# Attention maxima over up to 1024 keys in two neighbouring PSUM banks, and three banks instead of four for the exponentials' scores

## The edit

A maximum tile covers up to 1024 keys in a tile of two banks; it is filled by two sets of four matmuls of up to 512 columns and read by one reduce. Two such tiles (four banks) stand where three of one bank stood, and the exponentials' ring goes from four banks to three. The plan that weaves tiles and units is computed from the new list of tiles (8 instead of 16 in a step of the first attention, 24 instead of 40 in a head of the second), with `TURN_LAG` as before.

```diff
--- before.py
+++ after.py
@@ -72,13 +72,14 @@
         for c in range(NC):
             for j in range(TPC):
                 keys = (c * TPC + j + 1) * P if causal else T
-                for part, key0 in enumerate(range(0, keys, CH)):
-                    tiles.append((h * NC + c, j, part, key0, min(CH, keys - key0)))
+                for part, key0 in enumerate(range(0, keys, MAX_KEYS)):
+                    tiles.append((h * NC + c, j, part, key0, min(MAX_KEYS, keys - key0)))
     return tiles
 
 
-MAX_SLOTS = 3
-EXP_SLOTS = 4
+MAX_SLOTS = 2
+MAX_KEYS = 2 * CH
+EXP_SLOTS = 3
 PROB_SLOTS = 3
 STACKS = 3
 PV_LAG = 4
@@ -156,7 +157,7 @@
         QS, KS = sb("QS", [P, STACKS, T], BF16), sb("KS", [P, STACKS, T], BF16)
         v_head = sb("v_head", [P, 2, NT, VW], F32)
         probs = sb("probs", [P, PROB_SLOTS, TPC, CH], F32)
-        part_max = sb("part_max", [P, 2, TPC, T // CH], F32)
+        part_max = sb("part_max", [P, 2, TPC, T // MAX_KEYS], F32)
         neg_max = sb("neg_max", [P, 2, TPC], F32)
         m_rest = sb("m_rest", [P, TPC], F32)
         m_cols = sb("m_cols", [P, 2, PARTS, TPC], BF16)
@@ -166,7 +167,7 @@
         lower = sb("lower", [P // 2, CH], F32)
         none = sb("none", [P, VW], BF16)
 
-        ps_max = [ctx.enter_context(nc.psum_tensor(f"{name}_ps_max{s}", [P, CH], F32)) for s in range(MAX_SLOTS)]
+        ps_max = [ctx.enter_context(nc.psum_tensor(f"{name}_ps_max{s}", [P, MAX_KEYS], F32)) for s in range(MAX_SLOTS)]
         ps_exp = [ctx.enter_context(nc.psum_tensor(f"{name}_ps_exp{s}", [P, CH], F32)) for s in range(EXP_SLOTS)]
         ps_out = ctx.enter_context(nc.psum_tensor(f"{name}_ps_out", [P, CH], F32))
 
@@ -310,9 +311,12 @@
                     pe.wait_ge(max_taken, k - MAX_SLOTS + 1)
                 out = ps_max[k % MAX_SLOTS]
                 masked = causal and key0 + n == (i + 1) * P
-                for r in quarters:
-                    mm = nc.tensor.matmul(out[r, 0:n], QS[0:ROWS, s, i * P + r.start:i * P + r.stop],
-                                          KS[0:ROWS, s, key0:key0 + n], start=True, stop=not masked)
+                for bank in range(0, n, CH):
+                    width = min(CH, n - bank)
+                    for r in quarters:
+                        mm = nc.tensor.matmul(out[r, bank:bank + width], QS[0:ROWS, s, i * P + r.start:i * P + r.stop],
+                                              KS[0:ROWS, s, key0 + bank:key0 + bank + width],
+                                              start=True, stop=not masked or bank + width < n)
                 if masked:
                     for r in quarters:
                         mm = nc.tensor.matmul(out[r, n - P:n], mem.ident_bf[:, r], mem.hide_later_keys[:, :],
```

## What the kernel has to compute

```python
# layer 0, T = 2048 tokens, H = 16 heads of HD = 8
scores = einsum('bhqd,bhkd->bhqk', q, k) / SCALING
att = softmax(scores, axis=-1)
out = einsum('bhal,bhlv->bhav', att, v)
...
# layer 1, the same size, causal
scores = einsum('bqhd,bkhd->bhqk', q, k) * SCALE + causal_bias
attn = softmax(scores, axis=-1)
out = einsum('bhqk,bkhd->bqhd', attn, v)
```

## Where the time went without the edit

| | before |
|---|---|
| median of 3 runs | 1786.27 us (1783.18 to 1790.97) |
| profiled execution | 1788.63 us, span 1786.8 us |
| PE busy | 1595.0 us (89%) |
| VectorE (DVE) busy | 1396.4 us (78%) |
| ScalarE (ACT) busy | 1253.8 us (70%) |
| GpSimd (POOL) busy | 851.6 us (48%) |
| 300 to 500 us, in the first attention: PE, DVE, ACT busy | 200.00, 190.72, 171.40 us |
| 1500 to 1600 us, in the second: PE, DVE, ACT busy | 96.54, 84.61, 79.92 us |

### Profiler output for the unedited kernel

One profiled execution on the slowest core, in us unless ns is written; L12 is line 12 of the kernel. 1 busy time (PEld: TensorE's weight loads), 2 busy tenths in 40 slices (PEclk: granted clock), 3 DMA queues, 4 the chain that ended last, 5 costly groups with the idle time before them and its releaser, 6 DMA issues. The chain is left out here.

```text
span 1786.8 us, 57692 instructions
## 1 busy us (share of the span) xinstructions
PE 1595.0 (89%) x23272; PEld 1010.1 (57%) x23272; DVE 1396.4 (78%) x2796; ACT 1253.8 (70%) x2835; POOL 851.6 (48%) x1326
## 2 busy tenths in 40 slices
PE   3599999999999999968996699674899999999888
PEld 2166566666666666556774477542455555555452
DVE  6589999999999999548874688545788888888444
ACT  3178888888888888738992599632578778778731
POOL 2024444444444444447862578311366766766710
PEclk9599999999999999989998999896799999999988
DMA  2100220000000000001110011102010000000000
GB/s 81 50 17 22 75 66 29 19 16 18 20 20 19 16 16 2 2 1 28 41 38 4 7 35 42 26 0 95 20 38 28 26 30 27 20 30 17 3 1 24
DMA packets 32638, 47.66 MB, mean 27 GB/s; under 512 B 13168, under 2 KB 20834, under 8 KB 32372
## 3 DMA queue, kind: packets, MB, share of 16 engines
q1 hardware_dynamic: 32372, 43.97, 8.0%
HBM read 27.04 MB, written 7.34 MB: 19 GB/s over the span
## 5 line engine op out<-in xcount | busy, mean ns | idle before, releaser
L426 DVE TENSOR_REDUCE mix_part_max<-mix_ps_max 128x1 f32<-128x512 f32 (+3 forms) x1664 | 985.4, 653 | 136.2 <-PE mix_ps_max L314 94.4
L401 ACT ACTIVATE mix_probs<-mix_ps_exp 128x512 f32<-128x512 f32 (+3 forms) x1664 | 829.8, 578 | 172.2 <-PE mix_ps_exp L342 125.5
L314 PE MATMUL mix_ps_max<-mix_KS,mix_QS 72*32 72x512 bf16 (+2 forms) x6656 | 713.2, 380 | 34.3 <-DMA mix_KS<-k_parts 31.1
L342 PE MATMUL mix_ps_exp<-mix_QS,mix_KS 75*32 75x512 bf16 (+3 forms) x6656 | 708.9, 373 | 17.3 <-DMA mix_QS<-mix_m_rows 16.5
L368 PE MATMUL mix_ps_out<-mix_probs,mix_v_head 128*32 128x512 f32 (+4 forms) x3584 | 446.1, 544 | 1.2 <-ACT mix_probs L401 0.9
L314 PEld LDWEIGHTS mix_ps_max<-mix_KS,mix_QS 72*32 72x32 bf16 x6656 | 265.5, 97 | 258.5 <-DVE mix_part_max L426 114.8
L342 PEld LDWEIGHTS mix_ps_exp<-mix_QS,mix_KS 75*32 75x32 bf16 x6656 | 290.4, 99 | 163.9 <-issue 85.0
L245 POOL CAST mix_m_cols<-mix_neg_max 128x4 bf16<-128x4 f32 x128 | 23.8, 186 | 506.6 <-DVE mix_neg_max L432 504.4
L368 PEld LDWEIGHTS mix_ps_out<-mix_probs,mix_v_head 128*32 128x32 f32 x3584 | 173.6, 112 | 25.2 <-issue 3.7
L264 POOL TENSOR_TENSOR mix_halves<-mix_outs,mix_lower 64x512 f32<-64x512 f32 x128 | 163.3, 1276 | 10.2
L268 POOL TENSOR_TENSOR heads_out<-mix_halves,mix_lower 32x512 f32<-32x512 f32 x128 | 163.1, 1274 | 10.2
(11 more groups left out here) (212 smaller groups left out, 1968.5 us busy)
## 6 DMA issues: line engine op xcount, KB each, us to landing
mix_QS<-q_parts SPq DMA_DIRECT2D x96, 96.0 KB
mix_KS<-k_parts SPq DMA_DIRECT2D x96, 96.0 KB
local_v_shift<-local_v SPq DMA_DIRECT2D x62, 128.0 KB, 2.2
mix_QS<-mix_m_rows SPq DMA_DIRECT2D x384, 1.0 KB
q_parts<-proj_parts SPq DMA_DIRECT2D x6, 512.0 KB, 2.8
k_parts<-proj_parts SPq DMA_DIRECT2D x6, 512.0 KB, 2.9
wqkv<-in_wqkv SPq DMA_DIRECT2D x2, 768.0 KB
rot_cos<-in_rotary SPq DMA_DIRECT2D x2, 512.0 KB
```

Source lines behind the costliest of these rows:

```text
L314: mm = nc.tensor.matmul(out[r, 0:n], QS[0:ROWS, s, i * P + r.start:i * P + r.stop], KS[0:ROWS, s, key0:key0 + n], start=True, stop=not masked)
L342: mm = nc.tensor.matmul(out[r, 0:n], KS[0:KROWS, s, kb * P + r.start:kb * P + r.stop], QS[0:KROWS, s, c * CH + first * P:(c + 1) * CH], st ...
L401: nc.scalar.activation(probs[:, b % PROB_SLOTS, j, first * P:CH], ps_exp[unit_at[u] % EXP_SLOTS][:, 0:(TPC - first) * P], ACT.Exp, scale=S ...
L426: nc.vector.tensor_reduce(part_max[:, g % 2, j, part:part + 1], ps_max[k % MAX_SLOTS][:, 0:n], AX.X, ALU.max).then_inc(max_taken, 1)
```

## Forecast, written ahead of the run

TensorE was taken as the limit in the first attention, VectorE close behind. Turn 13, ramps -3, GpSimd waits -8, VectorE waits -2, smaller ring in the second attention +8 gave +8 us: 1794 us, range 1770 to 1816.

## Measured

New time over old: 1.0404, so slower.

The changed kernel took 1862.69 us (median of 4 runs, 1861.62 to 1864.65) against 1786.78 us for the kernel before (now a median of 4 runs): a ratio of 1.0404, 95% interval 1.0364 to 1.0444. It is slower by 76 us, where 1794 us, with a range up to 1816 us, had been forecast.

What follows compares the result with a forecast made beforehand.

Steps and rivals of the forecast that it cites:

- TensorE sets the pace and VectorE's relief is off the path: First attention: TensorE is the limit at 2.61 us between product groups, VectorE close behind at 2.49; its savings mostly off path.
- The turn's wait for a bank: First attention: the unit behind the turn waits for the second exponential, about 0.2 us in each of 64 steps, 13 us.
- The second attention was forecast to gain 2 us: Second attention: 8 us saved on GpSimd waits and 2 on VectorE waits, against 8 us added by the smaller exponential ring.
- The wait for GpSimd: Second attention: the turn, later behind its maxima, saves perhaps 8 of the 12 to 14 us TensorE waits for GpSimd.
- The ring's cost in the second attention: Second attention: three exponential banks add perhaps 8 us to the 9.7 us of waits for exponentials.
- VectorE's saving: Both attentions: fewer reduces at roughly 0.1 us fixed cost each give VectorE about 50 and 25 us back, mostly off path.
- The ramps: The two ramps, where maxima run ahead alone, save 3 us on the path.
- The strongest way to the other side: ScalarE keeps ahead of three banks, first attention stays at 2.61 us, second loses GpSimd and VectorE waits: 1770 us; faster 0.24.

## Afterwards

### Why the prediction was wrong

**The main cause.** The kernel is slower mainly because TensorE, which sets the pace in both attentions, now waits for banks of PSUM that are not yet free. The two attentions lost 73.1 us. The first lost 41 of them, to three exponential banks together with the new order: with order and ring as changed and the maxima in four single banks read 512 keys at a time it took 721.3 us (changed kernel 721.0, before 680.3), while the ring of three alone, in the old order, left it at 679.7 us. The second lost 32 us, 22 of them to the maxima's two slots of two banks and their wide reduces: in the same run with four single banks it took 444.6 us (changed 466.8, before 434.4). Its other 10 us come from order and ring together; they lie in its first and its last head, as told below. How much of the first attention's 41 us the new order would cost with enough banks for all is not known: with four exponential banks and three single banks of maxima it took 703.4 us, with more waiting for the maxima's banks (240.6 us of weight loads over both attentions, 114.8 before).

**That TensorE sets the pace and VectorE's relief is off the path** was right. In the first attention the groups of four units between two sets of value products, 2.61 us long, went to 2.67 us, and to 3.16 us where the turn is (the small product that transposes a step's maxima and takes a bank of the exponentials), while VectorE's waits grew.

**The turn's wait for a bank** was found in the right place, between the third and fourth unit of a group, but mis-sized: 0.2 us a step, 13 us, against 0.55 us more in that group. The prediction counted from the first fill of maxima behind the products and had TensorE at the unit behind the turn at 1.6 us and the second exponential done at 1.8. In the trace that fill begins at 505.80 us, and the exponential's bank is free at 507.87: at 2.07 us. The fills came as counted; the reader was later. ScalarE starts 0.50 us after the first of its two units begins to fill, at 506.23 us, and then takes 0.52 + 0.61 us for the two, which is 1.6 us from the start of the fill. With the turn moved to the head of its group, the first attention came back by 32.3 us, from 721.0 to 688.7; a step went from 11.18 to 10.75 us, which is 27 us in 64 steps, and the rest is at the attention's ends. A second part was not foreseen: in each other group too the fourth unit meets the ring of three. Its weight load waits 0.39 us for the first exponential, and the three plain groups of a step take 8.02 us in place of 7.90. A whole step, from one group of products to the fifth, went from 515.96 - 505.44 = 10.52 us to 510.77 - 499.59 = 11.18 us, which is 42 us in 64 steps.

**The second attention was forecast to gain 2 us and lost 32.** This is the step that failed outright. The prediction took it that a VectorE with less to do would keep TensorE waiting less, and no term of its sum stood for the maxima's coarser slots. But TensorE waits for a free slot, not for VectorE's busy share: VectorE's maxima in both attentions fell from 985.4 to 949.0 us, and TensorE's wait for them in the second rose from 0.7 to 24.1 us. One such place in the changed kernel's timeline:

```profile
1504.58 0.60 PE L317 MATMUL mix_ps_max<-mix_KS,mix_QS 72*32 72x512 bf16 x8
...
1505.23 0.28 PE L317 MATMUL mix_ps_max<-mix_KS,mix_QS 72*32 72x256 bf16 x4
...
1505.23 1.56 DVE L430 TENSOR_REDUCE mix_part_max<-mix_ps_max 128x1 f32<-128x1024 f32 x2 [0.68 <-PE mix_ps_max L317]
...
1506.51 0.61 PE L317 MATMUL mix_ps_max<-mix_KS,mix_QS 72*32 72x512 bf16 x8 [0.51 <-DVE mix_part_max L430]
```

A full tile and a short one of 256 keys hold both slots, the short one with a bank unused. The next fill waits until the reduce of 1024 is over. In four single banks one would still be free, and another would come free half-way. With the two slots kept but each bank read by its own reduce, the second attention was 460.9 us: 16.3 us of the 22.2 are the slots, 5.9 the wide reduce. The Trainium skill (Perfetto Trace Analysis, Optimization Strategy) says that a gap which keeps coming back on the engine that should be saturated can mean too little PSUM for the next tile; the trace agrees, by that 0.51 us and by the 0.39 to 0.41 us of weight-load waits for exponentials in the first attention.

**The second attention's other 10 us** lie at its ends, and the prediction had no term for them. In the kernel with four single banks of maxima, order and ring as changed, the first of the 16 heads took 48.7 us (before 37.6, changed 47.8) and the last 27.7 (23.9, 27.9), while the fourteen between them took 368.2 us, less than the 372.9 before. In the changed kernel's first head TensorE waited 11.2 us for the turned maxima's transfers, in place of 6.4, and the mean granted clock was 0.73 of full speed in place of 0.81. So the later turn does cost time there, though not in the first attention (7.8 us of waits for these transfers in place of 6.9). With the turn 4 items earlier the changed kernel's first head took 44.9 us and its last 23.5. How much of the first head's loss is the lower clock was not separated.

**The wait for GpSimd** was forecast to shrink, and did: 13.9 us before, not in the list after. It did not shorten the changed kernel, since the waits for slots came in its place. In the new order with four exponential banks and single banks of maxima, where they did not, the fourteen middle heads were 7.0 us shorter than before, which fits the 8 us forecast.

**The ring's cost in the second attention**, 8 us forecast, was of the right size: 14.1 us in the old order alone, and 444.6 - 437.9 = 6.7 us in the new one (there a bank went from the exponentials to the maxima at the same time).

**VectorE's saving** was put at 75 us and was 36 us: a wide reduce takes 1.19 us of busy time against 2 x 0.62, so a dropped reduce saves 0.05 us and not 0.1. The Trainium skill (VectorE: DVE Perf Modes, The TRN2 errata) gives a read from PSUM 120 cycles plus one for each element at 0.96 GHz, by which two of 512 and one of 1024 are an estimated 0.12 us apart. As lengths of single instructions the trace roughly agrees (2 x 684 - 1221 = 147 ns); in a row of reduces much of that is hidden by overlap already, and the busy time decides. None of it was on the path.

**The ramps**, the stretches at an attention's start and end where maxima or units run alone, were to give 3 us. The first exponential starts at 82.4 us against 82.5, and what the first attention takes beyond 64 of its steps went from 680.3 - 64 x 10.52 = 7.0 to 721.0 - 64 x 11.18 = 5.5 us; the second attention's ends grew instead.

**The strongest way to the other side**, 1770 us, asked for a ScalarE that stays ahead of three banks; in the first attention it does so only in the old order, and even there the whole took 1804.2 us.

### What to carry to other kernels

When a ring of PSUM banks is cut or its tiles made larger, don't count busy time; write down, for each fill in TensorE's order, when the bank it needs comes free: start of fill, delay until the reader starts, the readers ahead, its own length. An order that bunches fills, and a small odd job that takes a slot of the ring (here the turn), ask for a bank more than the even order; where the bank can't be had, move the odd job to where the ring is empty, which was worth 32 us here for one constant. Tiles of unlike size belong in slots of the smallest unit, since a short tile in a large slot wastes what the ring is short of; where every tile was full, in the first attention, the two large slots cost nothing beside four single banks (721.5 us against 721.3, with the exponentials' ring as the limit). And look at the first and the last round apart from the rest: an order that was faster in the middle lost 15 us at the ends.

### What the runs showed of the hardware

One reduce of 1024 keys freed its banks later than two of 512, though it is less work (1.19 us of busy time against 2 x 0.62). In the timeline of the kernel with four single banks of maxima (order and ring as changed) the pair filled from 504.38 us is followed by its reduces from 504.82 us on, 0.44 us later, since the first needs only the first bank; the wide one of the changed kernel, filled from 500.45 us, starts at 501.11, 0.66 us later, and ends at 502.34. Two narrow ones with nothing behind them took 1.29 us in that kernel, so a pair is read 0.44 + 1.29 = 1.73 us after its fill begins, against 1.89 us for the wide one. That fits the second attention's heads with wide and narrow reduces in the same two slots, 27.91 and 27.55 us.

The kernel with four single banks, the pair and then two reduces with nothing behind them:

```profile
504.38 0.61 PE L325 MATMUL mix_ps_max<-mix_KS,mix_QS 72*32 72x512 bf16 x8
...
504.82 2.48 DVE L437 TENSOR_REDUCE mix_part_max<-mix_ps_max 128x1 f32<-128x512 f32 x4 [0.19 <-PE mix_ps_max L325]
...
1483.91 1.29 DVE L437 TENSOR_REDUCE mix_part_max<-mix_ps_max 128x1 f32<-128x512 f32 x2 [0.68 <-PE mix_ps_max L325]
```

The changed kernel:

```profile
500.45 0.60 PE L317 MATMUL mix_ps_max<-mix_KS,mix_QS 72*32 72x512 bf16 x8
...
501.11 1.23 DVE L430 TENSOR_REDUCE mix_part_max<-mix_ps_max 128x1 f32<-128x1024 f32 x1 [0.32 <-PE mix_ps_max L317]
```

The order in which TensorE fills banks decided whether a bank was needed at all: three exponential banks cost the first attention nothing with one unit between two fills of 512 keys, while with units in pairs and the turn behind the third it lost 41 us, 32 of which came back when the turn alone was moved.
